# Spreading expert weights by matmul instead of by DMA in two 8-expert layers of a one-core kernel

## The edit

The store of the share rows to DRAM and the broadcast loads are gone. VectorE now writes the share rows in the type fp32r to partitions 0 to 7 of `shares`, and the rest of the value (fp32 minus fp32r) to partitions 32 to 39. For every expert GpSimd copies a column that is one in the two partitions of this expert, and zero elsewhere, into `pick`; TensorE multiplies by this column, repeated 128 times, once for each half of the tokens, into PSUM bank 6; and ScalarE copies the bank to the tile `t3`, from which VectorE reads the shares. The remaining edits move semaphore counts.

```diff
--- before.py
+++ after.py
@@ -203,10 +203,6 @@
         wqs = w8[:, 0, 0, :]
         kmax0 = qz[:, 2 * HT:2 * HT + P]
         shares = qz[0:64, 0:2 * HT].rearrange("p (h n) -> p h n", h=2)
-        share_rows = klo[0:E8, 1, :]
-        spread8 = [[place[:, u * T:(u + 1) * T].rearrange("p (h n) -> p h n", h=2) for u in range(2)]
-                   for place in (kbf[:, 5 * T:7 * T], qz[:, 0:2 * T].bitcast(F32))]
-        cscr = nc.dram_tensor("comb_scratch", [2, E8, T], F32, kind="Internal").ap()
         hid = probs[:, 0:2, :].rearrange("p a (f h n) -> p (a f) h n", f=2, h=2)
         kvscr = nc.dram_tensor("kv_scratch", [NP, 2, NC, P, HT], F32, kind="Internal").ap()
         kscr = nc.dram_tensor("k_scratch", [P, 2, SP], F32, kind="Internal").ap()
...
@@ -893,19 +889,31 @@
                                               route[:, 7, t * E8:(t + 1) * E8], ident[:, :])
                         mm.then_inc(s["turned"], 1)
                     for h in range(2):
+                        if e:
+                            weight8(n, u, h)
                         if h == 0:
                             pe.wait_ge(s["eo_used"], n + 1)
                         for f in range(NF):
                             pe.wait_ge(s["hid_ready"], n * NF + f + 3)
+                            if e == 0 and h == 1 and f == NF - 1:
+                                weight8(n, u, h)
                             mm = pe.matmul(ps[:, 4 + h, :], wts[:, F + f * D:F + (f + 1) * D], hid[:, f, h, :],
                                            start=(f == 0), stop=(f == NF - 1))
+                        if e == 0 and h == 0:
+                            pe.wait_ge(s["w_copied"], 3 + 2 * m)
+                            weight8(n, u, h)
                         if h == 0 and m == 1:
                             pe.wait_ge(s["rb_ready"], 1)
-                            pe.wait_ge(s["w_copied"], 3)
                             for f in range(NF):
                                 pe.matmul(ps[:, 7, e:e + 1], wts[:, F + f * D:F + (f + 1) * D],
                                           rb1[:, 0, e * NF + f:e * NF + f + 1], start=(f == 0), stop=(f == NF - 1))
                     mm.then_inc(s["eo_ready"], 1)
+
+                def weight8(n, u, h):
+                    pe.wait_ge(s["ccol_ready"], n + 1)
+                    pe.wait_ge(s["cb_copied"], n * 2 + h + 1)
+                    pe.matmul(ps[:, 6, :], pick[0:64, u:u + 1].to_broadcast([64, P]), shares[:, h, :],
+                              start=True, stop=True).then_inc(s["cb_ready"], 1)
 
                 for i in range(E8 // 2):
                     for u in range(2):
...
@@ -1439,16 +1447,23 @@
                         act.activation(probs[:, r, 0:T].rearrange("p (h n) -> p h n", h=2), ps[:, 2 * r:2 * r + 2, :],
                                        ACT.Exp, scale=scale).then_inc(s["exp_done"], 1)
 
-            def experts8():
+            def experts8(m):
                 with act.Fori(0, E8 // 2) as i:
                     for u in range(2):
                         e = i * 2 + u
+                        n = e + E8 * m
                         for f in range(NF):
-                            act.wait_ge(s["h_ready"], e * NF + f + 1)
-                            if f == 0:
-                                act.wait_ge(s["eo_ready"], e + 2)
-                            act.activation(hid[:, f, :, :], ps[:, 2 * (f % 2):2 * (f % 2) + 2, :], ACT.Gelu,
-                                           bias=b1c[:, 0, bass.ds(e * NF + f, 1)]).then_inc(s["hid_ready"], 1)
+                            if m == 0:
+                                act.wait_ge(s["h_ready"], n * NF + f + 1)
+                                if f == 0:
+                                    act.wait_ge(s["eo_ready"], n + 2)
+                                act.activation(hid[:, f, :, :], ps[:, 2 * (f % 2):2 * (f % 2) + 2, :], ACT.Gelu,
+                                               bias=b1c[:, 0, bass.ds(e * NF + f, 1)]).then_inc(s["hid_ready"], 1)
+                        for h in range(2):
+                            act.wait_ge(s["cb_ready"], n * 2 + h + 1)
+                            if h == 0:
+                                act.wait_ge(s["eo_used"], n + 1)
+                            act.activation(t3[:, h, :], ps[:, 6, :], ACT.Copy).then_inc(s["cb_copied"], 1)
 
 
             act.wait_ge(s["consts_set"], NCONST - 4)
@@ -1478,7 +1493,7 @@
             act.activation(route[:, 2, 0:NT * E8], route[:, 1, 0:NT * E8], ACT.Exp).then_inc(s["route_act"], 1)
             act.wait_ge(s["in_cols"], 16 * NCOLS)
             load_table(1, ACT.Gelu)
-            experts8()
+            experts8(0)
             load_table(5, ACT.Sqrt)
 
 
@@ -1566,6 +1581,7 @@
             act.wait_ge(s["route_in"], 2)
             act.activation(route[:, 2, 0:NT * E8], route[:, 1, 0:NT * E8], ACT.Exp).then_inc(s["route_act"], 1)
             load_table(5, ACT.Sqrt)
+            experts8(1)
 
 
             layernorm(7)
...
@@ -1763,7 +1779,18 @@
                             pool.wait_ge(s["av_done"], gh * ST + t - 1 + TILES[2] + 1)
                             stage_values(t - 1, (t - 1) % RING, g)
 
+            def weights8(m):
+
+                pool.wait_ge(s["comb_ready"], m + 1)
+                with pool.Fori(0, E8 // 2) as i:
+                    for u in range(2):
+                        n = i * 2 + u + E8 * m
+                        pool.wait_ge(s["eo_ready"], n + 1)
+                        pool.tensor_copy(pick[:, u:u + 1], picks[:, bass.ds(i * 2 + u, 1)]).then_inc(s["ccol_ready"], 1)
+
+
             stage0()
+            weights8(0)
 
             for p in range(NP):
                 pool.wait_ge(s["b1_copied"], p + 1)
@@ -1773,6 +1800,7 @@
                     pool.tensor_copy(qp[:, p % 2, h, :], qo[:, p, h, :]).then_inc(s["q_copied"], 1)
             stage2()
 
+            weights8(1)
             mode3 = mode_of(pool, 3)
             with pool.If(mode3 >= 1):
                 stage_maxima(3, 0, TILES[3], cst[:, 0, :], lambda t: ctxT[:, bass.ds(t * P, P)], lambda: None)
@@ -2229,7 +2257,10 @@
 
             def shares8(m):
                 dve.wait_ge(s["turned"], 4 + m)
-                dve.tensor_copy(share_rows.rearrange("p (h n) -> p h n", h=2), ps[0:E8, 6:8, :]).then_inc(s["w_copied"], 1)
+                dve.tensor_copy(shares[0:E8], ps[0:E8, 6:8, :]).then_inc(s["w_copied"], 1)
+                dve.wait_ge(s["w_copied"], 2 + 2 * m)
+                dve.tensor_tensor(shares[32:32 + E8], ps[0:E8, 6:8, :], shares[0:E8].bitcast(F32), ALU.subtract)\
+                    .then_inc(s["w_copied"], 1)
 
             def experts8(m):
                 then(dve.memset(t2, 0.0))
@@ -2250,13 +2281,13 @@
                                 shares8(1)
                         dve.wait_ge(s["moe_acc"], n + 1)
                         dve.wait_ge(s["eo_ready"], n + 3)
-                        dve.wait_ge(s["spread_in"], 16 * (n + 1))
+                        dve.wait_ge(s["cb_copied"], n * 2 + 3)
                         if m == 0:
-                            dve.scalar_tensor_tensor(out=t1, in0=ps[:, 4:6, :], scalar=b2c[:, 0, e:e + 1], in1=spread8[m][u],
+                            dve.scalar_tensor_tensor(out=t1, in0=ps[:, 4:6, :], scalar=b2c[:, 0, e:e + 1], in1=t3,
                                                      op0=ALU.add, op1=ALU.mult).then_inc(s["eo_used"], 1)
                         else:
 
-                            dve.tensor_tensor(t1, ps[:, 4:6, :], spread8[m][u], ALU.mult).then_inc(s["eo_used"], 1)
+                            dve.tensor_tensor(t1, ps[:, 4:6, :], t3, ALU.mult).then_inc(s["eo_used"], 1)
                         dve.wait_ge(s["eo_used"], n + 2)
                         dve.tensor_tensor(t2, t2, t1, ALU.add).then_inc(s["moe_acc"], 1)
                         if n == 0:
...
@@ -2817,15 +2848,6 @@
                 for m, into in enumerate((kk, vv)):
                     sp.dma_start(into[c][:, 0:wd], kvscr[p, m, c, :, 0:wd]).then_inc(s[f"kv_in{k}"], 16)
 
-            def spread_in8(m, e):
-
-                if e >= 2:
-                    sp.wait_ge(s["eo_used"], e + E8 * m)
-                if e or m:
-                    sp.wait_ge(s["spread_in"], 16 * (e + E8 * m))
-                sp.dma_start(spread8[m][e % 2].rearrange("p h n -> p (h n)"), cscr[m, e:e + 1, :].to_broadcast([P, T]))\
-                    .then_inc(s["spread_in"], 16)
-
             def experts8(m, l, free):
                 sp.wait_ge(s["x_ready"], free)
                 for e in range(E8):
@@ -2835,14 +2857,6 @@
                     sp.dma_start(slot[:, 0:F], a[l + "W1"][e, :, :]).then_inc(s[f"moe_w{u}"], 16)
                     sp.dma_start(slot[:, F:2 * F].rearrange("p (f d) -> p f d", f=NF),
                                  a[l + "W2"][e, :, :].rearrange("(f p) d -> p f d", p=P)).then_inc(s[f"moe_w{u}"], 16)
-                    if e == 1:
-                        sp.wait_ge(s["w_copied"], m + 2)
```

(24 more changed lines are left out.)

## What the kernel has to compute

```python
# first 8-expert block (fp32)
comb = jnp.sum(jax.nn.one_hot(top_i, E, dtype=x.dtype) * gate_probs[..., None], axis=-2)
h = jax.nn.gelu(jnp.einsum('bsd,edf->ebsf', x, W1) + b1[:, None, None, :], approximate=False)
eo = jnp.einsum('ebsf,efd->ebsd', h, W2) + b2[:, None, None, :]
out = jnp.einsum('ebsd,bse->bsd', eo, comb)
# second 8-expert block
full = jax.lax.map(expert_fn, (W1, b1, W2, b2))      # relu(xn @ W1_e + b1_e) @ W2_e + b2_e
sel_full = jnp.take_along_axis(full, idx[..., None], axis=2)
c = jnp.einsum('ef,efh->eh', jax.nn.relu(b1), W2) + b2
output = jnp.sum(scores[..., None] * (sel_full - c[idx] + c.sum(axis=0)), axis=2)
```

## Baseline

| | before |
|---|---|
| median of 3 runs | 3777.96 us |
| lowest, highest | 3775.11, 3778.5 us |
| the profiled execution | 3775.11 us, span 3773.4 us |
| mean granted TensorE clock | 0.993 |
| busy over the span | TensorE 97%, ScalarE 67%, VectorE 48%, GpSimd 13% |
| 879.0 to 995.5 us (first expert stage), 116.5 us | TensorE 115.16, VectorE 40.03, ScalarE 40.22 us busy, DMA 0.35 |
| 3282.5 to 3407.5 us (second expert stage), 125.0 us | TensorE 119.52, VectorE 63.51, ScalarE 0.00 us busy, DMA 0.19 |

### One profiled run, no edit

The page is one execution under the profiler, slowest core; times in us unless marked ns, Lnnn a source line. Parts: engine busy times, 40 slices in busy tenths (PEclk is TensorE's granted clock), DMA queues, the critical chain, the costliest instruction groups (busy, mean ns, idle before and its releaser), DMA issues.

```text
span 3773.4 us, 83491 instructions
## 1 busy us (share of the span) xinstructions
PE 3653.7 (97%) x32080; PEld 1363.8 (36%) x32084; DVE 1795.6 (48%) x1812; ACT 2520.5 (67%) x2536; POOL 501.8 (13%) x1836
## 2 busy tenths in 40 slices
PE   8999999999899999999999999999999999899999
PEld 4333333334433333333333333343222223344444
DVE  3222222224377777877777877753221211354344
ACT  6999999993355555555555555569999999401321
POOL 1222222220000000000000000023332232101200
PEclk9999999999999999999999999999999999999999
DMA  6323232213211111111111110000000000020000
GB/s 197 102 69 105 83 103 84 98 70 104 78 35 39 40 39 40 39 40 39 40 39 40 39 40 5 1 24 4 4 4 4 4 30 2 29 61 1 0 13 29
DMA packets 107295, 171.34 MB, mean 45 GB/s; under 512 B 23380, under 2 KB 46320, under 8 KB 105440
## 3 DMA queue, kind: packets, MB, share of 16 engines
q1 hardware_dynamic: 106976, 166.62, 13.8%
HBM read 101.63 MB, written 64.95 MB: 44 GB/s over the span
## 4 chain that ended last, share of the span: by engine, by line
PE 78%; ACT 12%; issue 5%; DVE 4%; DMA 0%; ACTq 0%; SPq 0%; POOL 0%; DVEq 0%; POOLq 0%
PE ps L1004 18%; PE ps L1029 18%; PE ps L689 11%; ACT probs L1391 7%; PE ps L621 4%; ACT probs L1402 4%; PE ps L511 3%; PE ps L517 3%; PE ps L900 3%; PE ps L1193 2%; PE ps L1204 2%; PE ps L886 2%; PE ps L1253 2%; PE ps L651 1%; PE ps L1267 1%
## 5 line engine op out<-in xcount | busy, mean ns | idle before, releaser
L1512 ACT ACTIVATE probs<-ps 128x1024 f32<-128x1024 f32 x808 | 827.8, 1024 | 587.7 <-PE ps L1004 575.5
L1402 ACT ACTIVATE probs<-ps 128x1024 f32<-128x1024 f32 x1200 | 1119.4, 1031 | 51.2 <-PE ps L621 34.9
L2361 DVE TENSOR_TENSOR vbuf<-vbuf,probs 128x1024 f32<-128x1024 f32 x784 | 953.2, 1224 | 330.4 <-ACT probs L1512 330.3
L689 PE MATMUL ps<-probs,vst 128*32 128x512 f32 x6400 | 845.1, 599 | 27.0 <-ACT probs L1402 24.1
L2161 DVE COPY qs<-ps 128x512 f32<-128x512 f32 (+1 forms) x208 | 141.7, 681 | 565.5 <-PE ps L511 278.6
L1391 ACT ACTIVATE probs<-ps 128x1536 f32<-128x1536 f32 x268 | 362.1, 1623 | 3.5 <-PE ps L669 1.8
L1674 POOL CAST kst<-kb 128x128 fp32r<-128x128 f32 (+1 forms) x800 | 252.4, 316 | 743.0 <-PE ps L689 594.8
L1004 PE MATMUL ps<-probs,kb 64*64 64x512 f32 x2560 | 332.2, 589 | 0.0
L1029 PE MATMUL ps<-probs,qz 64*64 64x512 f32 x2048 | 266.4, 590 | 1.8 <-DVE kb L2386 1.8
L1029 PE MATMUL ps<-probs,kb 64*64 64x512 f32 x2048 | 265.8, 589 | 0.0
L1686 POOL COPY vst<-vbuf 128x36 f32<-128x36 f32 (+1 forms) x816 | 194.3, 238 | 438.5 <-PE ps L689 432.3
(11 more groups left out here) (439 smaller groups left out, 3696.6 us busy)
## 6 DMA issues: line engine op xcount, KB each, us to landing
kv_scratch<-qs SPq DMA_DIRECT2D x192, 256.0 KB, 2.0
kb<-kv_scratch SPq DMA_DIRECT2D x72, 256.0 KB, 2.9
qz<-kv_scratch SPq DMA_DIRECT2D x56, 256.0 KB, 2.9
kb<-k_scratch SPq DMA_DIRECT2D x12, 816.0 KB, 6.9
vbuf<-in_L_ffn_W SPq DMA_DIRECT2D x32, 256.0 KB, 3.1
klo<-kv_scratch SPq DMA_DIRECT2D x32, 256.0 KB, 2.9
qs<-kv_scratch SPq DMA_DIRECT2D x32, 256.0 KB, 2.9
kb<-comb_scratch SPq DMA_DIRECT2D x8, 512.0 KB, 5.1
```

Of the source, the lines that this page charges most:

```text
L689: mm = pe.matmul(ps[band, 6 + half, :], vst[:, r, band], probs[:, r, j * HT:(j + 1) * HT], start=start, stop=stop)
L1402: act.activation(probs[:, r, b * T:(b + 1) * T].rearrange("p (h n) -> p h n", h=2), ps[:, 2 * buf:2 * buf + 2, :], ACT.Exp, scale=HD8 ** - ...
L1512: act.activation(pr1[:, (u + (u == LAST1) + 2 * odd) % 4], ps[:, 2 * b:2 * b + 2, :], ACT.Exp, scale=HD64 ** -0.5)\
L2361: dve.tensor_tensor(sum1[:, odd, h], sum1[:, odd, h], e, ALU.add).then_inc(s["added"], 1)
```

## Expected

TensorE was taken to set the pace in both expert stages; removed transfers gave about nothing, and 32 added matmuls at 0.28 us made 9.0 us on 3778.0, so 3787 us, range 3781 to 3794, with 0.64 for slower.

## Timing with the edit

Slower: a run takes 0.55% more time than it did.

| | before | changed |
|---|---|---|
| median | 3778.23 us (4 runs) | 3799.19 us (4 runs) |
| lowest, highest | 3775.11, 3779.04 | 3793.16, 3800.05 |
| span of the profiled execution | 3773.4 us | 3800.3 us |
| mean granted clock, profiled | 0.993 | 0.990 |
| busy over the span | TensorE 3653.7, ScalarE 2520.5 us | TensorE 3681.9, ScalarE 2539.7 us |

The changed kernel is slower: ratio 1.0055, 95% interval 1.0043 to 1.0067, or 21.0 us by the medians. The forecast was 9 us.

What follows compares the result with a forecast made beforehand.

Steps and rivals of the forecast that it cites:

- What bounds the expert stages: Both expert stages: TensorE sets the pace, in the second with one VectorE step; additions except 32 matmuls lie off the path.
- Removing the DMA gives nothing back: Expert stages: the 2 stores and 16 broadcast loads lay off the path, so removing them gives back about nothing.
- The rival: Third stage: key and value loads start earlier, winning back the matmuls' cost, 3779 us; no change 0.33, faster 0.03.
- The price of a spread matmul: Output phase of the experts: 2 added matmuls per expert, 32 in all, 0.28 us each, 9.0 us.
- the dear case: Output phase: each added matmul breaks the stream like a whole fp32 pass of 0.43 us, 14 us, 3792 us.
- cheap case: Output phase: each added matmul is fully pipelined, about 7 us in all, 3785 us.

## Afterwards

### Why the prediction was right about the path and wrong about the price

**What bounds the expert stages: right.** The forecast had TensorE set the pace, and every other added piece off the path. TensorE set the pace in the first stage, and TensorE with one VectorE step in the second, and both still do. An expert went from 13.74 to 14.98 us in the first and, by the chain, from 15.35 to 16.49 in the second. The 32 ScalarE copies of about 0.6 us, GpSimd's pick copies and VectorE's subtractions appear in no step of the experts' chain.

**Removing the DMA gives nothing back: right.** The rival, that loads for the next attention would start earlier and win the cost back, did not show. Before the change VectorE waited for a broadcast load once, 4.8 us, while TensorE was still busy. From the first matmul of that attention to its last product it took 2212.54 us before and 2212.22 us after.

**The price of a spread matmul (the one that brings an expert's shares to all partitions): wrong, and this is the miss.** The forecast took the same instruction from the last layer, where a pair lasts 0.72 us, took off the 0.16 us by which durations overlap, and came to 0.28 us each, 9 us for 32, with 0.43 us each and 14 us in all as the dear case. In the middle of the fp32 stream a lone spread matmul costs 0.62 us (first stage; 0.57 on average in the second), and the kernel became 21.0 us slower, 3799.19 us where the forecast ended at 3794. The duration of an instruction does not hold what it does to its neighbours: the fp32 matmuls behind it took 3.63 us instead of 3.43, and its own weight load could not hide under the matmuls ahead. In the last layer the chain of waits of the former kernel does not even go through the pair (3678.05 to 3678.77), but through a VectorE copy of 0.57 us beside it, so what the pair costs a stream cannot be read there:

```profile
3677.79 0.34 PE ps L1246 x3
...
3678.24 0.57 DVE cst L2611
...
3678.86 3.70 PE ps L1253 x8
```

With the two matmuls of an expert put side by side in the stream of the first stage, the pair lasted the same 0.72 us and cost 0.85 us. A lone one is dearer than half a pair, since each pays both edges, the steps from 128 rows to 64 and back.

**The main cause of the slowdown: 32 lone matmuls over 64 rows inside a stream of matmuls over 128 rows.** With the spread matmul widened to 128 rows, and its type, its waits and everything else kept, the kernel took 3785.61 us instead of 3799.19, and an expert 14.19 instead of 14.98 us. With 64 rows kept and the type made fp32 like its neighbours, the extra 0.2 us on each side stayed, and the kernel took 3819.47 us. With 4 columns in place of 512 (which leaves out most tokens' shares), 0.40 us of the 0.62 was still there, and the kernel took 3791.28 us. So the change of row form, there and back, costs 0.40 us a time and the columns 0.22. That the array runs empty at such a step is what the load times suggest; the runs show that the price goes with the rows, not what happens inside. The Trainium skill, in "TensorEngine Tiling (Array Packing)", section Key Properties, says: "Changing tiling mode (not just tile) drains the TensorE". By the section Available Configurations there, 64-row tiles are another mode than 128 rows. The 0.40 us between the two forms, gone at 128 rows, agrees.

**The sum.** First stage 8 x 1.24 = 9.9 us; second stage 8 x 1.14 = 9.1 us (there one of the two follows the eight one-column matmuls and costs a little less); 19.0 of the 21.0 us. Of these, some 12 are the edges and 7 the columns. The forecast's cheap case of 7 us was the columns alone: that is what was measured with 128 rows, 3785.61 - 3778.11 = 7.5 us, and 32 x 0.23 = 7.4. The stages of the profiled executions differ by more, 11.1 and 12.2 us: each starts with hidden matmuls that are the same work, and that took 9.82 us at a granted clock of 0.71 where they took 8.67 at 0.80 before, and 6.74 at 0.54 where they took 3.70 at 1.00.

**What stays open.** 2.0 us of 21.0 are not in that sum. In these terms the interval of the ratio goes from 16 to 25 us, so they may be nothing. The clock can account for them: of all runs made, those whose mean granted clock reads 0.992 have a median of 3797.15 us in the changed kernel (3 of its 15) and of 3778.11 us in the kernel before (13 of its 15), and these are 19.0 us apart, as the sum says. The median clock of the 15 runs is 0.991 in the changed kernel and 0.992 before. Whether the change lowers the clock, and by what, no run isolated.

### What to carry to other kernels

Price an instruction put into a saturated TensorE stream by what the stream loses, from the start of the piece ahead of it to the end of the piece behind it, and not by its own duration taken from a place where the stream was waiting anyway. Give a small matmul in such a stream the same row form as its neighbours, by filling up its contraction with zero rows, or set several of them side by side: here widening saved 0.39 us of 0.62, though the added rows do nothing useful, and pairing saved 0.39 us a pair. And a transfer that no engine on the path waits for cost nothing here, so replacing it by matmuls on the engine that sets the pace could only add time.

### What the runs showed of the hardware

- Changing from 128-row matmuls to a 64-row one and back cost about 0.40 us, whatever ran between: 4 columns (0.40), 512 in one pass (0.62, of which 0.22 columns), 512 in fp32 (1.05 + 0.20 = 1.25, of which 0.86 columns), two matmuls of 512 (0.85, of which 0.45 columns).
- Changing the type did not: fp32r between fp32 matmuls, all over 128 rows, cost 0.22 to 0.24 us for 512 columns, no more than the columns.
- Nor did the transposes (L888), which use 8 columns of the array with 128 rows: the changed kernel's chain has them right ahead of output matmuls that take 3.44 us, the plain length.

```profile
889.26 0.88 PE ps L888 x8
890.13 3.44 PE ps L900 x8
```

- Weight loads of the plain stream run under the matmul ahead of them, with all of them on the same 128 rows: a load of 0.19 us every 0.43 us, and no gap between the matmuls. The Trainium skill, in "TensorE: Matmul & The Clock Gate", section The mechanism (Part 3), says in its list of what overlaps that a load overlaps running matmuls only where the row group differs; ahead of that list it also names the background weight buffer as a target of loads that are pulled ahead. This trace shows overlap with equal row groups, and next to none for the load that goes from 128 rows to 64 (920.01, when the matmuls ahead end at 920.08). Where the list differs, the measurement decides.
- The same eight passes at the start of the second expert stage took from 3.70 to 6.74 us by the granted clock. In the changed kernel, after 5.17 us in which TensorE waited for VectorE, they ran at a mean granted clock of 0.54, close to the lower of the two levels, 1.2 GHz, and took 6.74 us; in the kernel before, after 3.47 us idle, they ran at 1.00, the level of 2.4 GHz, and took 3.70. The length of the idle time does not settle it: with the spread matmul over 4 columns it was 3.47 us as well, and they took 6.61 us at 0.55; with the spread matmul over 128 rows it was 5.17 us, and they took 5.29 at 0.69. The windows of the changed and of the former kernel:

```profile
3295.53:3302.27 6.74, 6.74 (x10) 2.76 (x11) 2.54 (x2) 0.00 (x0) 0.00 (x0) 0.54 0.00 0
```

```profile
3284.79:3288.49 3.70, 3.70 (x10) 1.66 (x11) 2.54 (x2) 0.00 (x0) 0.00 (x0) 1.00 0.00 0
```

Columns: window, its length, busy us of TensorE, weight loads, VectorE, ScalarE, GpSimd, then granted clock, DMA share and GB/s.
